# A macaron block (FFN, attention, FFN): attention without barriers, its weights split in the first FFN's drain, and the last group's rounding on two engines

## The edit

The barriers around the products and inside attention are gone; one remains, ahead of FFN run 1. Buffers are laid out anew, so that the attention weights' buffers lie over FFN buffers that fall free during the drain. Twelve of the 32 weight tiles (the 8 of Wo, 4 of Wv) are loaded and split into two bf16 parts during the drain, and Wo's transposes and its product with the value bias are done there. The small bias products use float32 sums made on VectorE. In the key stage the norm of a tile is done two tiles ahead, the values alternate between two PSUM places, and two query blocks follow each tile from the fifth on; the first two norms of a key stage are done in the stage before it. In both FFN runs two of three pairs of the last group are scaled and rounded by VectorE.

```diff
+def on_vector(pair):
+    return pair >= NHC * (NG - 1) and pair % 3 != 0
...
+DRAIN = NHC * NG
+P_LOAD = [DRAIN + 1] * 2 + [DRAIN + 7 + 4 * m for m in range(6)] + [DRAIN + 36, DRAIN + 37] + [DRAIN + 38] * 2 + [None] * 20
+P_HIGH = [DRAIN + 5 + 4 * m for m in range(8)] + [DRAIN + 38 + m for m in range(4)]
...
 def tensor_program(q):
         ffn_matmuls(q, 0)
-        barrier(q, 't', 1)
         product_matmuls(q)
-        barrier(q, 't', 2)
         for s in range(NSEQ):
             key_matmuls(q, s)
-            barrier(q, 't', 3 + 2 * s)
             row_matmuls(q, s)
-            barrier(q, 't', 4 + 2 * s)
+        barrier(q, 't', 1)
         ffn_matmuls(q, 1)
...
 def ffn_vectors(q, run):
+            if quantised(G) and on_vector(pair_of(G)):
+                pair = pair_of(G)
+                y, s2 = pair_tile(G)
+                q.wait_ge(*act_done.at(run, 's2bc', pair // NHC))
+                v.tensor_tensor(y, y, s2, ALU.mult).then_inc(*vec_done.after(run, 'scaled', pair))
+                q.wait_ge(*mm2_done.at(run, k2_free(pair)))
+                q.wait_ge(*vec_done.at(run, 'scaled', pair))
+                v.tensor_scalar(two(f_k2[:, pair % NK2 * 512:(pair % NK2 + 1) * 512]), y, magic, magic, ALU.add,
+                                ALU.subtract).then_inc(*vec_done.after(run, 'k2', pair))
+            if run == 0 and G - 1 in P_HIGH:
+                split_low(q, P_HIGH.index(G - 1))
...
 def key_matmuls(q, s):
         for i in range(NKC):
             if i + 1 < NKC:
                 key_transposes(q, s, i + 1)
             values(i)
-            if i % 4 == 3:
-                for c in range(NDC):       # eight query blocks
+            if i >= 4:
+                for n in range(2 * i - 8, 2 * i - 6):
+                    queries(n)
+        for n in range(2 * NKC - 8, 2 * NKC):
+            queries(n)
...
 def key_vectors(q, s):                    # and key_scalars likewise
         for i in range(NKC):
+            if i + 1 < NKC:
+                key_copy(q, s, i + 1)
+            if i + 2 < NKC:
+                key_norm(q, s, i + 2)
             q.wait_ge(*act_done.at('l V', s, i))
-            v.tensor_tensor(a_V[1][:, i * D:(i + 1) * D], po, a_V[0][:, i * D:(i + 1) * D], ALU.subtract
+            v.tensor_tensor(a_V[1][:, i * D:(i + 1) * D], v_bank(i), a_V[0][:, i * D:(i + 1) * D], ALU.subtract
                             ).then_inc(*vec_done.after('l V', s, i))
...
 def row_vectors(q, s):                    # and the other engines likewise
+            if s + 1 < NSEQ and i >= NKC - 1:
+                if i == NKC:
+                    key_copy(q, s + 1, 0)
+                key_norm(q, s + 1, i - NKC + 1)
```

More of the change, by code:

```diff
@@ L148, with k2_free, before_in_tmp @@
 LAST = NHC * (NG + 1) + LAG + 1
+def on_vector(pair):
+    return pair >= NHC * (NG - 1) and pair % 3 != 0
+def k2_free(pair):
+    g, m = divmod(pair - NK2, NHC)
+    return NHC + LAG + g * NHC + 8 * (2 * (m // 16) + 1) + m % 16 // 2
+def before_in_tmp(pair):
+    return max((m for m in range(max(0, pair - 6), pair) if not on_vector(m) and m % 2 == pair % 2), default=None)
+DRAIN = NHC * NG
+P_LOAD = [DRAIN + 1] * 2 + [DRAIN + 7 + 4 * m for m in range(6)] + [DRAIN + 36, DRAIN + 37] + [DRAIN + 38] * 2 + [None] * 20
+P_HIGH = [DRAIN + 5 + 4 * m for m in range(8)] + [DRAIN + 38 + m for m in range(4)]
+KEY_AT = 24
 W1_PLACE = (4, 5, 1, 6, 2, 7, 3, 0)
@@ L210, in build @@
     f_m2T = sb.take('F_m2T', NHC * D, BF16)
+    f_k2 = sb.take('F_k2', NK2 * 512, BF16)
+    f_s2bc = [sb.take(f'F_s2bc{i}', TG, F32) for i in range(2)]
+    f_tmp = [sb.take(f'F_tmp{i}', 512, F32) for i in range(2)]
+    f_xr = sb.take('F_xr', D, F32)
+    f_out = sb.take('F_out', D, F32)
     f_y = sb.take('F_y', 2 * NY * 256, F32)
@@ L219, in build @@
     f_k1tm = f_sq.bitcast(BF16)[:, 0:D]
[L220 to L223, removed]
+    f_xe = sb.take('F_xe', D, F32)
+    f_abs = [f_xe[:, i * TG:(i + 1) * TG] for i in range(2)]
+    k1e_at = sb.top
     f_k1e = sb.take('F_k1e', NDC * NE, BF16)
@@ L242, in half_piece @@
         return place[:, n % 2 * 2048:(n % 2 + 1) * 2048]
-    stage()
-    a_ub = sb.take('a_ub', D, F32)
-    a_ob = sb.take('a_ob', D, F32)
+    sb.top = ffn_end
     a_c = sb.take('a_c', NDC, F32)
@@ L273, in build @@
[L273 to L280, removed]
+    p_b = {w: sb.take(f'p_b{w}', NDC, F32) for w in 'qkv'}
+    p_bs = [sb.take(f'p_bs{hl}', NDC, BF16) for hl in 'hl']
@@ new lines, in build, with over @@
+    p_bb = sb.take('p_bb', NDC + 1, F32)
+    sb.top = k1e_at
+    l_st = [sb.take(f'l_st{i}', 8, F32) for i in range(2)]
+    r_st = [sb.take(f'r_st{i}', 16, F32) for i in range(2)]
+    def over(kb, name, n, dtype):
+        sb.top = floor + kb * 1024
+        return sb.take(name, n, dtype)
+    a_m = [over(16 * i, 'a_m' + 'hl'[i], NDC * D, BF16) for i in range(2)]
+    a_vo = [over(32 + 16 * i, 'a_vo' + 'hl'[i], NDC * D, BF16) for i in range(2)]
+    p_acc = [over(4 * i, f'p_acc{i}', D, F32) for i in range(2)]
@@ new lines, in build @@
+    r_P = [over(4 * i, 'r_P' + 'hl'[i], S, BF16) for i in range(2)]
+    r_PT = [over(8 + 4 * i, 'r_PT' + 'hl'[i], S, BF16) for i in range(2)]
+    r_x = [over(16 + 4 * i, f'r_x{i}', D, F32) for i in range(2)]
+    r_q = [[over(32 + 4 * i + 2 * j, f'r_q{i}' + 'hl'[j], D, BF16) for j in range(2)] for i in range(2)]
+    r_e = [over(40 + 8 * i, f'r_e{i}', S, F32) for i in range(2)]
+    a_V = [over((64, 132)[i], 'a_V' + 'hl'[i], NKC * D, BF16) for i in range(2)]
+    a_K = [over((100, 172)[i], 'a_K' + 'hl'[i], NDC * S, BF16) for i in range(2)]
@@ new lines, in build @@
+    p_w = {w: [over(at + 16 * i, f'p_{w}' + 'hl'[i], NDC * D, BF16) for i in range(2)]
+           for w, at in (('k', 64), ('v', 100), ('q', 132), ('o', 172))}
+    a_ob = over(164, 'a_ob', D, F32)
+    a_ub = over(168, 'a_ub', D, F32)
+    p_bo = over(168, 'p_bo', D, F32)
+    p_x = [over(204 + 4 * i, f'p_x{i}', D, F32) for i in range(4)]
+    p_ow = [[over(212 + 4 * i + 2 * j, f'p_ow{i}' + 'hl'[j], D, BF16) for j in range(2)] for i in range(2)]
+    l_x = [over(204 + 4 * i, f'l_x{i}', D, F32) for i in range(2)]
@@ L282, in signal @@
+    l_ln = [over(212 + 2 * i, 'l_ln' + 'hl'[i], D, BF16) for i in range(2)]
+    l_junk = l_ln[1]
+    l_q = [[over(at + 2 * i, f'l_q{at}' + 'hl'[i], 1024, BF16) for i in range(2)] for at in (216, 96)]
     def signal(name):
@@ L394, in ffn_loads @@
                 m1_pair(G // 2 + NM)
+            if run == 0:
+                for m in range(4 * NDC):
+                    if G == P_LOAD[m]:
+                        product_load(q, m)
             if quad(G) and quad(G)[2] == 1:
@@ L445, in key_loads, with product_load @@
-    def key_loads(q, s):
[L446 to L456, removed]
+    def product_load(q, m):
+        if m == 0:
+            q.wait_ge(*vec_done.at(0, 'hs', NG * NHC - 1))
+            for w in 'qkv':
+                q.e.dma_start(out=p_b[w], in_=d_bx[w]).then_inc(*ld_b.after_dma('columns'))
+        if 2 <= m < NDC + 2:
+            q.wait_ge(*vec_done.at('p lo', m - 2))
+        elif m == NDC + 2:
+            q.wait_ge(*at_tr.at(2 * NDC - 1))
+        elif m >= NDC + 4:
+            q.wait_ge(*vec_done.at('p lo', m - 4))
+        i = m % 2 if m < NDC else m % 4
+        w, t = 'ovqk'[m // NDC], m % NDC
+        q.e.dma_start(out=p_x[i], in_=d_wx[w][t * 128:(t + 1) * 128, :]).then_inc(*ld_p[i].after_dma(m))
+        if m == NDC + 3:
+            q.wait_ge(*pool_done.at(0, 'scaled', NG * NHC - 1))
+            q.wait_ge(*vec_done.at(0, 'k2', NG * NHC - 2))
+            q.e.dma_start(out=p_bo[0:1, :], in_=d_bx['o']).then_inc(*ld_b.after_dma('all'))
@@ new lines, in key_load @@
+    def key_load(q, s, i):
+        r = s * S + i * 128
+        if i >= 2 or s:
+            q.wait_ge(*vec_done.at('l r', *((s, i - 2) if i >= 2 else (s - 1, i + 14))))
+        else:
+            q.wait_ge(*vec_done.at('p lo', 4 * NDC - 2 + i))
+        q.e.dma_start(out=l_x[i % 2], in_=d_x1[r:r + 128, :]).then_inc(*ld_l[i % 2].after_dma(s, i))
+    def key_loads(q, s):
+        if s == 0:
+            for m in range(4 * NDC):
+                if P_LOAD[m] is None:
+                    product_load(q, m)
+            for i in range(NKC):
+                key_load(q, s, i)
+            return
+        q.wait_ge(*sc_done.at(s - 1, NKC - 1, NKG - 1))
+        q.wait_ge(*vec_done.at('r lo', s - 1, NKC - 1))
+        q.wait_ge(*st_mv.at('m'))
+        for hl in range(2):
+            q.e.dma_start(out=a_vo[hl], in_=d_vo[hl]).then_inc(*ld_vo.after_dma(s))
+        for i in range(2, 4):
+            key_load(q, s, i)
+        q.wait_ge(*pv_done.at(s - 1, NKC - 1))
+        q.wait_ge(*st_x[(NKC - 1) % 2].at('a', s - 1, NKC - 1))
+        q.wait_ge(*st_x[(NKC - 2) % 2].at('a', s - 1, NKC - 2))
+        for hl in range(2):
+            q.e.dma_start(out=a_m[hl], in_=d_m[hl]).then_inc(*ld_mv.after_dma(s))
+        for i in range(4, NKC):
+            key_load(q, s, i)
@@ L460, in row_loads @@
             t = s * NKC + i
+            if i == 0:
```

(196 more changed lines are left out.)

368 lines of the change are left out of this document (148 added, 220 removed).

## What the kernel has to compute

```python
x = x + 0.5 * ffn(layernorm(x), w1, conv_w, conv_b, w2)
x = x + attn(layernorm(x), Wq, bq, Wk, bk, Wv, bv, Wo, bo)   # one head of 1024, 2048 keys
x = x + 0.5 * ffn(layernorm(x), w1, conv_w, conv_b, w2)      # the same weights again

def ffn(x, w1, conv_w, conv_b, w2):
    h = bit_linear(x, w1)                  # tokens rounded to 8 bits, weights to -1, 0, 1
    h = silu(depthwise_conv1d(h, conv_w, conv_b))       # 3 taps along the sequence
    return bit_linear(h, w2)               # rounding scale: each token's largest |h|
```

## The kernel as it stood

| | |
|---|---|
| time, median of 3 runs | 5281.62 us (5207.72 to 5364.67) |
| the profiled execution: time, span of the slowest core | 5190.49 us, 5188.9 us |
| busy TensorE, VectorE, ScalarE, GpSimd | 84%, 44%, 42%, 26% |
| TensorE busy from 2500 to 2600 us (rows) | 100.00 us, clock 1.00 |
| TensorE busy from 1190 to 1210 us (drain of run 0) | 14.23 us, clock 0.83 |
| TensorE busy from 1431 to 1489 us (between the two products) | 17.98 us, clock 0.65 |
| TensorE busy from 2820 to 2840 us (between the sequences) | 0.00 us |
| GpSimd scaling, adding the constant, of one pair (L1369, L1371) | 1274 ns, 790 ns |

### Its profile

The page is one execution under the profiler, slowest core; times in us unless marked ns, Lnnn a source line. Parts: engine busy times, 40 slices in busy tenths (PEclk is TensorE's granted clock), DMA queues, the critical chain, the costliest instruction groups (busy, mean ns, idle before and its releaser), DMA issues.

```text
span 5188.9 us, 70844 instructions; the slowest of 8 cores (5173.4 to 5188.9 us)
## 1 busy us (share of the span) xinstructions
PE 4339.3 (84%) x25620; PEld 2437.0 (47%) x25620; DVE 2295.6 (44%) x3480; ACT 2153.4 (42%) x3363; POOL 1367.2 (26%) x1256
## 2 busy tenths in 40 slices
PE   1469999997865777899996777799999469999997
PEld 1446666663332333444443333344444246666663
DVE  4788888870222221122222222122222288888871
ACT  3678888873212221111111222111111278888873
POOL 0026666666000000000000000000000016666667
PEclk9699999998887889999998888999999699999999
DMA  7634444432121110111012111101110434444431
GB/s 244 231 114 144 138 135 139 139 98 73 61 82 61 33 33 25 45 37 37 37 37 93 37 33 33 36 26 37 37 37 33 146 118 132 141 143 135 136 114 53
DMA packets 147405, 449.39 MB, mean 87 GB/s; under 512 B 14425, under 2 KB 47193, under 8 KB 143474
## 3 DMA queue, kind: packets, MB, share of 16 engines
q1 hardware_dynamic: 103730, 386.14, 23.2%
q10 hardware_dynamic: 43328, 58.73, 3.3%
HBM read 352.53 MB, written 92.27 MB: 86 GB/s over the span
## 4 chain that ended last, share of the span: by engine, by line
PE 66%; ACT 11%; DVE 10%; issue 5%; DMA 4%; POOL 3%; ACTq 1%; DVEq 0%; POOLq 0%; SPq 0%
PE pma L585 23%; PE po L585 20%; PE po L559 10%; PE pma L510 10%; POOL c_F_tmp L1369 2%; DVE c_F_y L925 2%; ACT c_F_out L1185 1%; ACT c_F_y L1124 1%; ACT c_F_k L1142 1%; DVE c_F_y L928 1%; ACT c_F_y L1189 1%; DVE pma L877 1%; ACT c_F_abs L1133 1%; POOL c_F_tmp L1371 1%; DVE c_F_ln L910 1%
## 5 line engine op out<-in xcount | busy, mean ns | idle before, releaser
L510 PE MATMUL pma<-c_F_k,c_F_m1T 128*128 128x257 bf16 x8192 | 994.9, 275 | 139.8 <-DVE c_F_y L928 136.4
L559 PE MATMUL po<-c_F_m2T,c_F_k 128*128 128x512 bf16 x4096 | 966.2, 382 | 85.7 <-ACT c_F_out L1185 85.7
L510 PEld LDWEIGHTS pma<-c_F_k,c_F_m1T 128*128 128x128 bf16 x8192 | 795.3, 98 | 358.6 <-issue 166.0
L1369 POOL TENSOR_TENSOR c_F_tmp<-c_F_y,c_F_s2bc 128x512 f32<-128x512 f32 x512 | 652.2, 1274 | 600.3 <-ACT c_F_k L1142 382.6
L1340 POOL TENSOR_TENSOR c_r_x<-c_r_x,c_a_ob 128x1024 f32<-128x1024 f32 x32 | 75.1, 2348 | 2637.3 <-DMA c_r_x<-x1d 2637.3
L559 PEld LDWEIGHTS po<-c_F_m2T,c_F_k 128*128 128x128 bf16 x4096 | 397.4, 98 | 500.5 <-issue 117.4
L925 DVE SCALAR_TENSOR_TENSOR c_F_y<-pma,c_convc,c_F_y 128x512 f32<-128x512 f32 x512 | 383.6, 749 | 187.8 <-ACT c_F_y L1124 187.8
L1124 ACT ACTIVATE c_F_y<-pma,c_convb,c_convc 128x512 f32<-128x512 f32 x512 | 397.7, 777 | 140.1 <-DVE pma L877 103.3
L1371 POOL TENSOR_SCALAR c_F_tmp<-c_F_tmp,c_magic,c_onesc 128x512 f32<-128x512 f32 x512 | 404.3, 790 | 91.1 <-POOL c_F_tmp L1369 89.7
L1189 ACT ACTIVATE c_F_y<-c_F_y 128x512 f32<-128x512 f32 x512 | 321.2, 627 | 240.7 <-DVE c_F_y L928 240.0
L1142 ACT ACTIVATE c_F_k<-c_F_tmp,c_nmagic 128x512 bf16<-128x512 f32 x512 | 364.2, 712 | 111.4 <-POOL c_F_tmp L1371 111.4
(11 more groups left out here) (240 smaller groups left out, 6277.4 us busy)
## 6 DMA issues: line engine op xcount, KB each, us to landing
c_F_m1T<-m1Td SPq DMA_DIRECT2D x256, 512.0 KB, 3.9
c_F_x<-x_in SPq DMA_DIRECT2D x64, 512.0 KB, 4.2
c_F_x<-x2d SPq DMA_DIRECT2D x64, 512.0 KB, 4.3
c_F_xr<-x_in SPq DMA_DIRECT2D x32, 512.0 KB, 6.2
x1d<-c_F_out SPq DMA_DIRECT2D x32, 512.0 KB, 7.0
c_l_x<-x1d SPq DMA_DIRECT2D x32, 512.0 KB, 3.3
c_r_x<-x1d SPq DMA_DIRECT2D x32, 512.0 KB, 3.4
x2d<-c_r_x ACTq DMA_DIRECT2D x32, 512.0 KB, 2.7
```

Source lines behind the costliest of these rows:

```text
L510: ins = q.e.matmul(pma[G % 2][:, 255 + 257 * h:512 + 257 * h], f_m1T[G // 2 % NM][:, (j % 2 * NDC + dc) * 128:(j % 2 * NDC + dc + 1) * 128 ...
L559: ins = q.e.matmul(po[:, e * 512:(e + 1) * 512].rearrange('p (c n) -> p c n', c=4), f_k2[:, lo:lo + 128], blocks(f_m2T, 4 * e * H + j * 12 ...
L1369: v.tensor_tensor(two(tmp), y, s2, ALU.mult).then_inc(*pool_done.after(run, 'scaled', pair))
```

## Forecast, written ahead of the run

TensorE was taken to bound the kernel; savings of 25 + 4 + 137 + 200 + 38 + 18 = 422 us from the profiled 5190 gave about 4770, forecast as 4785 us, 80% between 4690 and 4890.

## Timing with the edit

The edit saved 9.6% of the run time.

The changed kernel takes 4709.49 us (median of 4 runs, 4707.94 to 5421.35) against 5252.93 us for the kernel before in its four runs (5207.72 to 5364.67); the ratio is 0.9037, with a 95% interval of 0.8987 to 0.9087. In some executions of either kernel the cores of one die or of both were granted a lower clock for a while and took longer: the ratio leaves these out, and where the profile of an experiment shows it (the barriers, the shared rounding undone, the splits two steps later), the four cores of the other die are read, against the same cores of the changed kernel.

A forecast was written before the change was run, and what follows sets the result against it.

The forecast's parts named there:

- key stages: Attention's key stages: with the norm two tiles ahead, 200 us of TensorE's 272.1 us of waits saved, some 15 us per sequence staying.
- query loads: Query loads at the start of attention's row stages: 18 us saved.
- The products: From run 0's drain to the first key tile: 195 us instead of 332, so 137 less, including a gap of 22 us.
- The turn between the sequences: Attention, from the rows of one sequence to the keys of the next: 38 us saved.
- The drain of run 0: End of the first FFN run: some 18 us of transposes and bias product come in, leaving about 4 us saved.
- The shared rounding: Last group's pairs, two in three on VectorE: second FFN run's drain falls from about 106 to 81 us, saving 25.
- The rival that I had named: All through attention: without pauses TensorE's clock is 0.83, some 2,300 us take 470 more, time 5240 us; no separate chance given.

The follow-up runs named there:

- run 1: Not a follow-up: the second FFN run inside the kernel; its drain took 109.2 us in the kernel before and 93.5 us in the changed kernel.
- run 0: Not a follow-up: the first FFN run inside the kernel; its drain took 109.0 us in the kernel before and 132.1 us in the changed kernel.

## Afterwards

### Why the prediction was right, and where it was off

The forecast was 4785 us, within 4690 to 4890, and the kernel took 4709.49, a ratio of 0.9037 (0.8987 to 0.9087). The mechanism was right: TensorE bounds the kernel, and the change takes away time in which it stood still. That the sum came so near is in part luck, because errors of both signs met in it: the key stages gave 85 us more than I counted, the two drains together 36 us less, and the other stretches 11 us more, 482 us of span instead of 422.

**The main cause is the order of the norm in the key stage.** Before, a tile's norm was finished only after the values of the tile two ahead of it had been copied out, and the values of the tile between stood behind its transposes in TensorE's queue, so TensorE waited in nearly every tile; now the norm is done two tiles ahead, under matmuls. With the norm alone put back to one tile ahead, the two key stages went from 344.0 to 498 us each, their length before the change: 309 of the 482 us that the span became shorter. Spread queries and a second PSUM place did nothing for that while the norm was late; with the norm early the second place gave 15 us, measured by taking it away. The spread queries, the early first norms and the sums on VectorE were not taken out one by one.

**The key stages were the term that was mis-sized.** I counted 200 us of waits there and 18 us of query loads; 303 us came. In the kernel before, TensorE's waits inside the two key stages add up to 220 us; of those for the normalised tile, 272.1 us in all, 28 of the 32 lie there (1609 to 2105.7 us and 2852.7 to 3346.6 us):

```profile
PE pmx L657 <- ACT c_l_lnh L1291: 102.7, 14, 8.7
PE pmx L657 <- ACT c_l_lnh L1291: 102.9, 14, 9.0
```

I had left some waits standing, and none stayed: 20 us. The larger part, some 65 us, is that I priced the waits as waits only. With the norm late again, 240 us of waits made 309 us of time: behind each of 28 waits the transposes and matmuls took longer (eight transposes 1.01 instead of 0.45 us, 48 matmuls 11.09 instead of 10.36 us in one tile), 2.5 us a wait in the mean, at a mean granted clock of 0.86 against 1.00 in windows of the first key stage. The two levels of the clock show directly there: behind a stop of 6.97 us the first 512-column matmuls start 0.43 us apart (1.2 GHz), later ones 0.216 us (2.4 GHz). The Trainium skill, page "TensorE: Matmul & The Clock Gate", Part 1, has the array at half its clock after idle time, with 426.7 and 215.7 ns from start to start at 512 columns; this trace agrees.

**The products were right in size**: 139.5 us less where I said 137. The gap from drain to first product fell from 68.6 us to 18.5 (I said 22), that between the products, in which two weights were loaded and split and the small products done, from 58.6 to 3.6, and that from the products to the first key tile from 35.4 to 1.6. The fall of the first gap was paid for in the drain: with no weights split there the gap was some 55 us and the products 36.9 us longer, but the drain 38.5 us shorter. With the five barriers alone put back the products became 18 us longer. No run isolates the other parts. The turn between the sequences, forecast at -38, gave -39.5; with the barriers back it was 23.3 us instead of 1.1.

**The drain of run 0 was the step that failed.** I took TensorE's own 368 matmuls (81 us) and 18 us of moved work as its end and counted 4 us saved; it became 23 us longer, 132.1 us. What I had put at nothing is the waiting for the splits that were moved there. Beside the drain of run 1, which has no splits (93.5 us), the moved transposes and the bias product took 19.6 us, TensorE waited 18.3 us for the splits and 6.3 us less for the output bank and a rounded pair, and the other matmuls took 7 us longer. A split of Wo stands in each of the four steps in which the output bank is emptied: its transposes, in order in TensorE's queue, wait until ScalarE has emptied the bank and made the high part (10.0 us in four splits), and then for VectorE's low part (8.3 us). With the splits (and six of their loads) two steps later the first of these waits were gone, 5.5 us stayed, and the drain was 118.4 us.

The low part itself took 2.59 instead of 1.21 us when GpSimd added the residual beside it; two steps later it still took 2.28 us, so the place in the order, and not this stretching, made most of the difference. The Trainium skill, page "SBUF — State Buffer", section "SBUF: two separate sides", says that a VectorE operation with two SBUF inputs and a GpSimd operation that reads SBUF shut each other out for the length of an instruction; the trace agrees: GpSimd's add ran until 1183.95, VectorE's subtraction, started at 1182.44, until 1185.03, and GpSimd's next product, usually 1.27 us, started at 1183.90 and ran until 1186.15, so that each ended 1.1 us after the one before it.

**The splitting in that drain brought nothing.** Without it the drain was 38.5 us shorter and the products 36.9 us longer, and the kernel took 4708.54 us, the same. Only moved out of the way of the emptied bank does it pay, by some 15 us.

**The shared rounding was over-rated.** I gave it 25 us in run 1's drain; the drain became 15.7 us shorter, and with the rounding all on GpSimd again it was 108.2 instead of 93.5 us. My 81 us left out 9.9 us of waits that stay between the matmuls, most of them for the output bank, and the scale's own small matmuls (1.5 us). In run 0 the sharing saved nothing (132.9 us with it, 129.6 without).

**The barriers** cost little by themselves: put back alone, they lengthened the kernel by some 52 us (medians of four cores), in loads and stores that nothing covers.

The rival that I had named, a clock of 0.83 all through attention once the pauses are gone, did not come in the profile: the key stage shows 1.00 over 330 us without a pause, and the mean clock rose from 0.939 to 0.973. The 0.83 had been read in a drain with pauses (14.23 of 20 us busy).

### What to carry to other kernels

Here a wait in the body of a loop, 28 times, was worth 309 us and five barriers 52 us. The price of such a wait was its length plus the slower matmuls behind it: look at the granted clock of the stretch, not at the wait alone. The cure was an order, the small serial chain issued two tiles ahead on the engines that carry it. Work moved into another engine's slack should not sit in program order behind an event that TensorE itself releases; here the same splits cost 18 us of waits at one step and 5.5 us two steps later.

### What the runs showed of the hardware

Two-input VectorE operations on SBUF and GpSimd operations stretch each other when they overlap: the subtraction of a 128x1024 tile took 2.59 us instead of 1.21 us, and GpSimd's product of a 128x512 pair 2.25 instead of 1.27 us. Sharing GpSimd's work with VectorE therefore slowed both: in run 1's drain VectorE's product of a pair took 1038 ns in the mean, with single ones at 0.68 us, and GpSimd's 1368 ns, against 1267 before.

TensorE pays for a stop behind it as well: behind each of 28 stops of some 7 to 9 us in the key stages its transposes and matmuls took 2.5 us longer, in the mean, than without the stops.
